# A new issue order for the sixteen steps of an attention iteration

**Trace summary.** The page is one execution under the profiler, slowest core; times in us unless marked ns, Lnnn a source line. Parts: engine busy times, 40 slices in busy tenths (PEclk is TensorE's granted clock), DMA queues, the critical chain, the costliest instruction groups (busy, mean ns, idle before and its releaser), DMA issues. The chain is left out here.

```text
span 2325.9 us, 51893 instructions
## 1 busy us (share of the span) xinstructions
PE 2098.6 (90%) x21220; PEld 1221.0 (52%) x21220; DVE 1945.7 (84%) x3489; ACT 1301.6 (56%) x2480; POOL 673.0 (29%) x430
## 2 busy tenths in 40 slices
PE   6989988998899889999999899899989987799997
PEld 3545544554455445555554454455545543566765
DVE  7887888888889888987989899798988850799997
ACT  2306666666666666665666667576666665233332
POOL 4002333333333332422333333333333332122121
PEclk9957899898888997987999999898998888899999
DMA  6842543343333333333333344344333330111110
GB/s 169 237 122 76 135 101 84 95 105 84 92 92 92 83 92 93 92 83 92 92 94 85 92 116 106 86 110 108 93 90 83 77 76 12 56 34 41 42 32 16
DMA packets 193567, 207.20 MB, mean 89 GB/s; under 512 B 14033, under 2 KB 176818, under 8 KB 191666
## 3 DMA queue, kind: packets, MB, share of 16 engines
q1 hardware_dynamic: 192178, 199.70, 34.2%
q0 software_dynamic: 1152, 4.19, 0.8%
HBM read 109.41 MB, written 93.34 MB: 87 GB/s over the span
## 5 line engine op out<-in xcount | busy, mean ns | idle before, releaser
L1195 DVE TENSOR_REDUCE amax<-psA 128x1 f32<-128x512 f32 x2048 | 1285.8, 682 | 226.7 <-PE psA L897 216.1
L1145 ACT ACTIVATE probs<-psS 128x512 f32<-128x512 f32 x1792 | 939.8, 610 | 394.6 <-PE psS L1003 390.2
L897 PE MATMUL psA<-keys,queries 48*128 48x512 f32 x2048 | 769.8, 504 | 58.2 <-DVE amax L1195 51.9
L1003 PE MATMUL psS<-queries,keys 52*128 52x512 f32 (+7 forms) x2176 | 572.6, 410 | 2.5 <-issue 2.5
L897 PEld LDWEIGHTS psA<-keys,queries 48*128 48x128 f32 x2048 | 340.1, 204 | 323.8 <-DVE amax L1195 282.1
L920 PE MATMUL psC<-probs,vals 128*32 128x512 f32 (+7 forms) x4352 | 504.6, 551 | 1.0 <-ACT probs L1145 0.7
L1003 PEld LDWEIGHTS psS<-queries,keys 52*128 52x128 f32 (+1 forms) x2176 | 318.8, 199 | 208.6 <-ACT probs L1145 184.4
L848 POOL TENSOR_TENSOR band_probs<-band_probs,side 128x2048 f32<-128x2048 f32 x64 | 290.8, 4569 | 60.1 <-PE psC L1015 60.1
L1140 ACT ACTIVATE band_probs<-psS 128x512 f32<-128x512 f32 x256 | 138.9, 595 | 198.9 <-PE psS L994 196.9
L835 POOL TENSOR_TENSOR ctx_ends<-ctx_scaled,rel_v_ends 128x256 f32<-128x256 f32 x32 | 20.7, 647 | 556.4 <-DVE ctx_scaled L1231 556.4
L920 PEld LDWEIGHTS psC<-probs,vals 128*32 128x32 f32 (+1 forms) x4352 | 90.6, 104 | 173.0 <-issue 141.2
(11 more groups left out here) (152 smaller groups left out, 2016.3 us busy)
## 6 DMA issues: line engine op xcount, KB each, us to landing
rel_skew<-rel_scores SPq DMA_DIRECT2D x32, 2048.0 KB, 8.4
rel_near<-rel_skew SPq DMA_DIRECT2D x128, 512.0 KB, 8.4
keys<-k_ring SPq DMA_DIRECT2D x48, 256.0 KB, 5.7
queries<-q_parts SPq DMA_DIRECT2D x192, 64.0 KB, 2.3
q_parts<-parts SPq DMA_DIRECT2D x16, 512.0 KB, 4.9
k_ring<-parts SPq DMA_DIRECT2D x12, 512.0 KB, 6.1
x_tok<-in_L_attn_x POOLq DMA_DIRECT2D x8, 512.0 KB, 5.7
ctx_d<-ctx_turned SPq DMA_DIRECT2D x64, 64.0 KB, 2.1
```

The source lines that it names most:

```text
L897: t.matmul(small("M", m, n), qs[r, qb, h // 2, u * P:(u + 1) * P], keys[r, par, h // 2, c0:c0 + NQ], start=True, stop=True).then_inc(small ...
L1003: ins = t.matmul(score("S", it, n, half)[:, o:o + k], keys[r, par, n % 2, c0:c0 + P], qs[r, qb, n % 2, q0:q0 + k], start=True, stop=True, ...
L1145: ins = a.activation(probs[:, probs_slot(it, n), half], src, ACT.Exp)
L1195: v.reduce_max(amax[:, place_of(h) * CH + u, k:k + 1], small("M", m, n), AX.X).then_inc(small_taken, 1)
```

**Starting point.**

| what | value |
|---|---|
| time, median of 3 runs | 2327.59 us (2321.77 to 2344.73) |
| time of the profiled execution | 2327.59 us |
| span of the profile | 2325.9 us |
| PE busy | 2098.6 us (90%) |
| DVE busy | 1945.7 us (84%) |
| ACT busy | 1301.6 us (56%) |
| POOL busy | 673.0 us (29%) |
| DVE row maxima of `M`, L1195 | 1285.8 us in 2048 |
| granted TensorE clock, mean | 0.896 |

**Task.**

```python
dist = jnp.clip(idx[None, :] - idx[:, None], -R, R) + R
q = q / jnp.sqrt(hd)
score = einsum('bhqd,bhkd->bhqk', q, k) + einsum('bhqd,qkd->bhqk', q, rel_emb_k[dist])
attn = softmax(score, axis=-1)
ctx = einsum('bhqk,bhkd->bhqd', attn, v) + einsum('bhqk,qkd->bhqd', attn, rel_emb_v[dist])
x = x + ctx.reshape(b, s, d) @ W_out + b_out
x = x + ffn(layernorm(x))      # gate, up, silu(gate) * up, down; each an fp4_linear
```

**Change tried.** Only the order strings differ. Each letter occurs as often in an iteration as before, and so every engine does the same operations. The number of `M` in the last three steps falls from 12 to 11.

```diff
 ORDER = (
-    "MMMNMMNMM", "VMCMNMMNMMRM", "MSSMSMSD", "MSSSXSMX",
-    "VMMMSVMSSSMM", "RMMVMSSSSM", "MBSMSSMSM", "VMSSMMSSV",
-    "MSMMSSSV", "MSMXSPMSSM", "VSMSMVSXMS", "MVSSSMSMV",
-    "MMSSMSS", "VSMMSSMSVTM", "SMSSMKFMMS", "SMSVSMMMVS",
+    "VMCMNMMDMNM", "MNMMRNMM", "SMSBMSMSM", "SMSVMSMSMRM",
+    "SMVSMSVMSM", "SMSMSMSM", "SMVSMSXSM", "SMVSMSMSVM",
+    "SMSMSVSM", "SMSMSXSM", "SMVSMSVSMM", "SXMSMVSXSM",
+    "SMSMSSMM", "SVSMSMS", "SMVSMSTMSM", "SMPSMKSVMSMMVF",
 )
```

More of the change, by code:

```diff
@@ L548 @@
 ORDER = (
-    "MMMNMMNMM", "VMCMNMMNMMRM", "MSSMSMSD", "MSSSXSMX",
-    "VMMMSVMSSSMM", "RMMVMSSSSM", "MBSMSSMSM", "VMSSMMSSV",
-    "MSMMSSSV", "MSMXSPMSSM", "VSMSMVSXMS", "MVSSSMSMV",
-    "MMSSMSS", "VSMMSSMSVTM", "SMSSMKFMMS", "SMSVSMMMVS",
+    "VMCMNMMDMNM", "MNMMRMNMM", "SMSBMSMSM", "SMSVMSMSMRM",
+    "SMVSMSVMSM", "SMSMSMSM", "SMVSMSXSM", "SMVSMSMSVM",
+    "SMSMSVSM", "SMSMSXSM", "SMVSMSVSMM", "SXMSMVSXSM",
+    "SMSMSSMM", "SVSMSMS", "SMVSMSTMSM", "SMPSMKSVMSMMVF",
 )
```

**After the run.** The kernel now needs 4.4% more time.

| | time, median | lowest to highest | ratio to before, 95% interval |
|---|---|---|---|
| before | 2328.44 us (4 runs) | 2321.77 to 2344.73 | |
| changed | 2436.68 us (4 runs) | 2423.65 to 2449.76 | 1.0443 (1.0389 to 1.0498) |

The changed kernel is slower by 108 us. These lines of its page answer to those of before: busy time of each engine, then three groups (busy us, mean ns; idle before, releaser).

The account below looks back on a forecast made before the run. TensorE and VectorE were taken as close to full inside iterations, with recoverable waiting at the boundary: 37 us plus nearly all of 19.1 us gives 56 us, or 2272 us; less 8 us of gain, 2280 us, range 2245 to 2325 us.

Parts of the forecast that it names:

- wait 62 us for their data at the boundary: Between iterations, TensorE's first N waits for slanted relative scores, then the shift: 19.1 + 16.7 + 26.0 = 62 us idle.
- 56 us of this wait: Boundary gain: 37 us from about 15 iterations at 2.5 us each, plus nearly all of 19.1 us from the others.
- three M and two S earlier: The band's V, which starts the boundary chain, moves ahead of about three M and two S, about 2.0 us.
- The 8 us taken off: Estimated allowance off the 56 us gain, because TensorE and VectorE, with less idle time, wait for each other more.
- The way to the other side: T and K stand later; the shift DMA landing last costs 2.7 us in 31 iterations, 85 us; about 2355 us.
- The chance of 0.12 for slower: Whole kernel: chance of slower by over 1%, beside 0.68 for faster by over 1% and 0.20 for within 1%.

**Why the prediction was wrong.**

**The cause.** The waits at the boundary between iterations went, and the time was lost again inside the iteration. In the changed order TensorE and VectorE starve and hold each other by turns. VectorE reduces the 64 products called M of an iteration to row maxima, and gets them through three banks. The new order puts two long TensorE blocks, the values of the near band (the second V) and the relative products (R), into step 3. At the end of an iteration the long blocks P, V, V, F and the next iteration's V stand almost in a row, with few M between them. VectorE ran dry 13.7 us in an iteration instead of 7.0, and yet its pace decided the time: with its row maxima cut from 0.68 to 0.42 us each the changed kernel fell from 2436.7 to 2306.2 us, while the same cut in the kernel before gave nothing (2330.7 against 2335.4 us). The placing of M matters as well: with only the letters M placed anew the changed kernel took 2287.7 us, and VectorE ran dry 8.4 us in an iteration. How much of these 149 us is VectorE's supply and how much the clock comes next.

**The shares.** In the trace an iteration takes longer when TensorE was at 1.2 GHz, the lower of its two levels (the other is 2.4 GHz), in more of it, so I compared iterations with at most 7 us at that level (between two copies of the context, 29 iterations of the one profiled execution of each kernel; all values are means in us). "Halves matched" takes the M of the changed kernel in a sequence in which fewer neighbouring matmuls use the same half of TensorE's 128 rows, "pairs" regroups M and S of the changed order into MM and SS, "boundary alone" changes only steps 0 to 3, and "shorter reduction" cuts the row maxima:

```
                          all      at 1.2 GHz   iterations with at most 7 us at 1.2 GHz
before                    55.60      11.35      52.77  (7)
changed                   59.97      14.95      55.96  (9)
halves matched            57.76      12.12      54.43  (8)
pairs                     59.04      12.95      56.28  (13)
boundary alone            55.48      11.89      53.37  (12)
M placed anew             54.36       4.12      53.70  (24)
shorter reduction         55.66      10.24      52.70  (19)
shorter, order of before  55.78      11.29      53.02  (3)
```

Of the 4.4 us that an iteration of the changed kernel is longer, 3.2 remain at a like clock; some 1.2 us come with the additional time at 1.2 GHz.

For M placed anew the last column flatters: its 24 iterations had 2.3 us at 1.2 GHz in the mean, the nine of the changed kernel 4.6 us. Among iterations with 3 to 7 us at that level it took 56.09 us (10 iterations) against 56.30 us (8). A finer comparison takes each group of steps (0 and 1, 2 and 3, 4 to 12, 13 to 15) only where it ran wholly at 2.4 GHz: steps 4 to 12 then took 26.58 us in the changed kernel, 24.16 us with M placed anew and 23.08 us with the shorter reduction, and the four groups together 53.53, 52.04 and 49.31 us. So the shorter reduction gave 4.2 of its 4.3 us without the clock. Placing M anew gave 1.5 of its 5.6 us without it, and by the column above at most 2.3; the greater part came with 10.8 us less at 1.2 GHz. Row halves may be a part of the loss: with the halves matched and the letters left alone the changed kernel took 2389.2 us, 47 us less.

**Point by point.**

- That the first near scores (N) of an iteration wait 62 us for their data at the boundary and that moving the band's V earlier removes it: right. The near products' waits of 69 us over 31 iterations fell to 10 us, and steps 0 and 1 became 4 us shorter.
- That 56 us of this wait come off the time: wrong, and this is the step that failed. The sum took the boundary wait as time on top of a fixed rest. The steps removed from there had to stand elsewhere, and they were put where VectorE then ran dry. With steps 0 to 3 changed alone the near products' waits fell from 69 to 24.5 us and the kernel took 2354.6 against 2326.0 us: VectorE waited 58 us more for M. (These waits are from an execution of 2324.3 us: they show that nothing came back, and not where the median lost 28 us.)
- That the band's V moves three M and two S earlier: a miscount that did not decide. Ahead of it in an iteration stand 19 M and 8 S before the change, 17 M and 6 S after it. That is two M, or 1.4 us instead of 2.0.
- The 8 us taken off because TensorE and VectorE would wait for each other more: the term that was mis-sized. VectorE's idle time in the 31 iterations grew by 449 - 284 = 165 us, although the boundary gave some back. The 8 us came from no row. The order strings could have been laid beside the 0.68 us of an M: how many M stand between two long blocks, against three banks.
- The way to the other side was a shift of the maxima that lands last because T and K, which prepare it, stand later: wrong in its mechanism, although its 2355 us pointed to the right side. N's wait for the shift is 0.2 us in the 31 iterations after the change.
- The chance of 0.12 for slower rested on that one mechanism. A change that moves nearly every letter of an order has others.

**What stays open.** Why the clock falls less with M placed anew (0.96) than in the other orders (0.88 to 0.91) was not isolated. With the same order, cutting the reduction took the time at 1.2 GHz from 14.95 to 10.24 us in an iteration, and TensorE's weight load waited 147 us for VectorE instead of 265. But with M placed anew that wait was 277 us and the time at 1.2 GHz only 4.12 us, so that wait alone does not tell how far the clock falls. The Trainium skill describes a kernel whose clock moves between its two levels because TensorE idles briefly and often between groups of matmuls as it cycles through PSUM banks ("TensorE: Matmul & The Clock Gate", section "A second HAM failure mode: psum-queue depth-cycling"); the shorter reduction agrees with that, the wait with M placed anew does not by itself, and no run here proves it. Why pairs of M and S won nothing while matched halves won 47 us was not separated either; the trace shows only that TensorE's weight load waited 327 us for VectorE with pairs, and 265 us in the changed kernel. The number of small banks was never varied, so that three are too few is argued and not shown. Nor was another wait separated: the weight load of the far scores (S) stood still for 75 us in the changed kernel without a cause that the trace names, against 10 us before, 54 us with pairs, 47 us with the shorter reduction and 19 us with M placed anew.

**What to carry to other kernels.**

When two engines are both near full and coupled through a few banks, a wait that a trace shows at one place is not a sum to be subtracted: first make the work of the engine that empties the banks cheaper in an experiment and see whether the time moves. It did not move before this change (2330.7 against 2335.4 us) and moved by 130 us after it. When an order of work is changed, count for every long block of the feeding engine how much the banks hold for the other one, and try other places for the short items. Here that alone was worth 149 us at unchanged work, but the greater part of it came with a higher granted clock (0.96 instead of 0.88 in the loop), so look at the clock before crediting the order with all of it.

**What the runs showed of the hardware.**

Two matmuls that follow each other and use different halves of the 128 rows (an M and an S) start 4 ns apart in the median at 2.4 GHz (806 such neighbours before the change); in the same half they start 232 to 336 ns apart. The halves are worked out from the order of the products. The 4 ns are no constant of such neighbours: in the changed kernel their median is 101 ns, and with the halves of M swapped in the order of before 230 ns. The Trainium skill states this overlap and an offset of about 4 ns ("TensorE: Matmul & The Clock Gate", section "The mechanism"); the trace of the kernel before agrees.

A small VectorE operation on SBUF can take ten times as long while GpSimd mixes the band. Before the change the longest of the 16 operations at L1317 took 3274 ns where the median is 308. One of them ran from 824.08 to 827.32 us, while GpSimd added the two halves of the band (128x2048) from 822.62 to 827.16 us: it ended 0.16 us after it. In the changed kernel the longest took 336 ns. That line alone accounts for 11 of the 50 us by which VectorE's busy time fell, from 1945.7 to 1895.6 us. The lines are of L1317 (count: shortest/median/longest ns), before and then after:

```profile
L1317 DVE TENSOR_SCALAR w_bits<-w_tmp x16: 276/308/3274, 336.1 to 1723.3; 128x256 int32<-128x256 int32 x12, 128x352 int32<-128x352 int32 x4
```

```profile
L1317 DVE TENSOR_SCALAR w_bits<-w_tmp x16: 277/284/336, 346.5 to 1850.9; 128x256 int32<-128x256 int32 x12, 128x352 int32<-128x352 int32 x4
```
